# The score order of the attention rows moved from a pass over z and two small matmuls into VectorE's 32x32 turns

**Trace summary.** How to read it: one execution, slowest core, us unless ns; L and a number is a source line. 1 busy time by engine, 2 the same in 40 slices (tenths; PEclk the granted TensorE clock), 3 DMA queues, 4 the chain that set the end, 5 groups by cost and what they waited for, 6 DMA issues and landing times.

```text
span 1175.0 us, 23015 instructions
## 1 busy us (share of the span) xinstructions
PE 1153.3 (98%) x6266; PEld 998.4 (85%) x6266; DVE 852.2 (73%) x1641; ACT 497.3 (42%) x741; POOL 607.3 (52%) x1084
## 2 busy tenths in 40 slices
PE   7999999999999999999999999999999999999996
PEld 7888888888888888888888888888888888888885
DVE  6665575665665686878877877877877778778785
ACT  6534334333342474344343344344344344344342
POOL 0277777777777630344453444444444444444443
PEclk9999999999999999999999999999999999999999
DMA  8666666667666478988888788788888778788863
GB/s 268 220 213 232 226 216 230 218 220 232 216 222 209 153 223 226 230 217 223 210 220 212 203 221 215 200 218 218 205 214 218 208 211 215 211 210 215 212 175 82
DMA packets 153097, 249.34 MB, mean 212 GB/s; under 512 B 16560, under 2 KB 111664, under 8 KB 153072
## 3 DMA queue, kind: packets, MB, share of 16 engines
q1 hardware_dynamic: 148560, 236.71, 72.9%
q0 software_dynamic: 4512, 12.33, 3.2%
HBM read 160.89 MB, written 20.97 MB: 155 GB/s over the span
## 4 chain that ended last, share of the span: by engine, by line
PE 94%; DVE 2%; ACT 1%; DMA 1%; issue 1%; POOL 0%; SPq 0%; ACTq 0%; DVEq 0%; POOLq 0%
PE o_bank L476 20%; PE o_bank L584 19%; PE s_pair L413 11%; PE s_pair L414 11%; PE s_pair L415 11%; PE o_bank L479 10%; PE o_bank L589 10%; ACT z_raw L718 1%; DMA dealt<-scores 1%; DVE x1T_split L822 0%; PE t_bank L447 0%; PE t_bank L572 0%; SPq L365 0%; DMA x_raw<-in_xT 0%; ACT x1T_split L708 0%
## 5 line engine op out<-in xcount | busy, mean ns | idle before, releaser
L1227 POOL TENSOR_TENSOR pT_split<-pT,pT_split 128x512 fp32r<-128x512 f32 x125 | 162.4, 1299 | 334.2 <-ACT pT_split L760 333.4
L476 PE MATMUL o_bank<-rhs_split,a_split 128*128 128x512 f32 x1024 | 321.7, 395 | 0.0
L760 ACT ACTIVATE pT_split<-pT 128x512 fp32r<-128x512 f32 x250 | 144.5, 625 | 250.9 <-DVE pT L982 163.2
L584 PE MATMUL o_bank<-rhs_split,pT_split 128*128 128x512 f32 x1024 | 247.0, 392 | 0.0
L822 DVE TENSOR_TENSOR pT_split<-pT,pT_split 128x512 fp32r<-128x512 f32 x125 | 156.6, 1253 | 113.2 <-ACT pT_split L760 110.3
L479 PEld LDWEIGHTS o_bank<-rhs_split,a_split 128*128 128x128 f32 x1024 | 192.4, 188 | 45.5
L686 ACT ACTIVATE a_split<-a_raw 128x1024 fp32r<-128x1024 f32 x128 | 135.7, 1062 | 207.7 <-DMA a_raw<-in_adjT 167.8
L584 PEld LDWEIGHTS o_bank<-rhs_split,pT_split 128*128 128x128 f32 x1024 | 189.6, 188 | 37.8
L753 ACT ACTIVATE scores<-scores,exp_bias 128x1024 f32<-128x1024 f32 x128 | 146.2, 1144 | 158.7 <-DVE exp_bias L975 158.7
L479 PE MATMUL o_bank<-rhs_split,a_split 128*128 128x256 f32 x1024 | 201.2, 278 | 0.0
L413 PE MATMUL s_pair<-x1T_split,z_tile 128*128 128x512 f32 x512 | 200.1, 391 | 0.0
(11 more groups left out here) (113 smaller groups left out, 1104.7 us busy)
## 6 DMA issues: line engine op xcount, KB each, us to landing
a_raw<-in_adjT SPq DMA_DIRECT2D x128, 512.0 KB, 5.9
dealt<-scores SPq DMA_DIRECT2D x512, 128.0 KB, 3.4
adj_ring<-in_adj SPq DMA_DIRECT2D x126, 512.0 KB, 4.7
z_scratch<-z_stage SPq DMA_DIRECT2D x32, 256.0 KB, 3.3
z_tile<-z_scratch SPq DMA_DIRECT2D x32, 256.0 KB, 4.0
x_raw<-in_xT SPq DMA_DIRECT2D x8, 512.0 KB, 4.2
resid<-in_x SPq DMA_DIRECT2D x32, 128.0 KB, 2.2
x_scratch<-normed POOLq DMA_DIRECT2D x32, 128.0 KB, 2.2
```

The source lines that it names most:

```text
L476: pe.matmul(o_bank[slot][:, :], a_split[:, slot, c, HI, cols], rhs_split[:, jt, :, :], start=(jt == 0), stop=False)
L584: pe.matmul(o_bank[slot][:, :], pT_split[:, piece % 4, HI, k, :], rhs_split[:, piece * GT + k, :, :], start=(piece == 0 and k == 0), stop= ...
L1227: pool.tensor_tensor(pT_split[:, PP * c % 4, LO], turned[:, 0:GT], pT_split[:, PP * c % 4, HI].bitcast(F32), ALU.subtract).then_inc(pT_lo_ ...
```

**Old kernel.**

- time, median of 3: 1178.26 us (1177.65 to 1178.27)
- the profiled execution's own time: 1176.71 us
- its span: 1175.0 us
- TensorE (PE) busy: 1153.3 us, 98%
- its weight loads (PEld): 998.4 us, 85%
- VectorE (DVE) busy: 852.2 us, 73%
- ScalarE (ACT) busy: 497.3 us, 42%
- GpSimd (POOL) busy: 607.3 us, 52%
- VectorE busy from 476 to 1150 us: 527.57 us of 674 us
- granted TensorE clock over the span: 0.998
- chain that ended last: PE 94%, DVE 2%, ACT 1%; of it the pass that adds z's bias (L718) 1%

**Computes.**

```python
def L0(x, adj, W, b):
    return relu((adj @ x) @ W.T + b)

def L1(x, adj, Wq, bq, Wk, bk, Wv, bv):
    q, k, v = x @ Wq.T + bq, x @ Wk.T + bk, x @ Wv.T + bv
    a = q @ k.T / sqrt(256) + adj + adj
    return softmax(a, axis=-1) @ v

x = layernorm(x + L0(x, adj, W, b))
x = layernorm(x + L1(x, adj, Wq, bq, Wk, bk, Wv, bv))
```

**Change tried.**

- The turn: VectorE writes the four quadrants' columns interleaved, `(w i q)` in place of `(w q i)`. The elements of one 32-run then lie four words apart in `pT` in place of side by side. Everything behind the turn, the result too, is now in score order.
- `adj`, `adjT` and the residual `x` are laid out on the host so that the first layer's rows come out in score order; the result is put back on the host.
- The row sums are reduced by VectorE straight from what ScalarE summed; the 32 products with `to_tile` and the one of c with `to_score` are gone, with both matrices.
- z is rounded to HI by one ScalarE pass from PSUM that adds the bias (before: a biasing pass that reordered, then a rounding pass), and its LO is made by VectorE from PSUM, bias included.

```diff
-                    act.activation(z_raw[:, half, :].rearrange("p (w i s) -> p s w i", w=GT, s=QUADS),
-                                   banks[half].rearrange("p (w s i) -> p s w i", w=GT, s=QUADS),
-                                   ACT.Identity, bias=bz_col[:, half:half + 1]).then_inc(z_biased, 1)
-                    act.wait_ge(z_biased, HALVES * g + half + 1)
-                    act.activation(z_stage[:, slot, HI, half], z_raw[:, half, :], ACT.Copy).then_inc(zv_hi, 1)
+                    act.activation(z_stage[:, slot, HI, half], banks[half], ACT.Identity,
+                                   bias=bz_col[:, half:half + 1]).then_inc(zv_hi, 1)
...
-            def z_lo(i, slot):
+            def z_lo(i, slot, banks=s_bank):
...
-                    lo_part(z_stage[:, slot, LO, half], z_raw[:, half, :], z_stage[:, slot, HI, half]
-                            ).then_inc(zv_ready, 1)
+                    dve.scalar_tensor_tensor(out=z_stage[:, slot, LO, half], in0=banks[half],
+                                             scalar=bz_col[:, half:half + 1],
+                                             in1=z_stage[:, slot, HI, half].bitcast(F32),
+                                             op0=ALU.add, op1=ALU.subtract).then_inc(zv_ready, 1)
...
-            def move_sums(t, slot):
-
-                pe.wait_ge(p_ready, SC * (t + 1))
-                need(pe, sum_found, t - 1)
-                pe.matmul(t_bank[slot][:, 0:SC], to_tile[:, :], row_sum_of[:, slot, :],
-                          start=True, stop=True).then_inc(sum_moved, 1)
...
-            pe.wait_ge(c_summed, GROUPS)
-            pe.matmul(t_bank[1][:, SC:SC + TILES], to_score[:, :], c_raw[:, :], start=True, stop=True
-                      ).then_inc(c_moved, 1)
...
                 turned = turned or pT
-                dve.transpose(turned[:, :, :].rearrange("p w (q i) -> p q w i", q=QUADS),
+                dve.transpose(turned[:, :, :].rearrange("p w (i q) -> p q w i", q=QUADS),
                               dealt[:, c % DR].rearrange("p q (w i) -> p q w i", i=S)
                               ).then_inc(pT_raw, 1)
...
             def invert_sum(t, slot):
-                dve.wait_ge(sum_moved, t + 1)
-                dve.tensor_reduce(row_sum[:, :], t_bank[slot][:, 0:SC], AX_X, ALU.add).then_inc(sum_found, 1)
+                dve.wait_ge(p_ready, SC * (t + 1))
+                dve.tensor_reduce(row_sum[:, :], row_sum_of[:, slot, :], AX_X, ALU.add).then_inc(sum_found, 1)
...
-            dve.wait_ge(c_moved, 1)
-            dve.tensor_scalar(c_all[:, :], t_bank[1][:, SC:SC + TILES], c_const[:, :], None, ALU.add
+            dve.wait_ge(c_summed, GROUPS)
+            dve.tensor_scalar(c_all[:, :], c_raw[:, :], c_const[:, :], None, ALU.add
                               ).then_inc(c_ready, 1)
...
+    def key_order(a):
+        return a.reshape(SC, WC, QUADS, S, -1).transpose(0, 2, 1, 3, 4).reshape(a.shape)
+
     x, adj = tile_order(x), tile_order(adj)
     adj_tiled = tile_order(adj.T).T
+    adj_keys = key_order(score_order(adj_tiled.T)).T
...
-        "x": np.ascontiguousarray(x.reshape(TILES, P, D)),
+        "x": np.ascontiguousarray(score_order(x)).reshape(TILES, P, D),
 
         "adjT": np.ascontiguousarray(
-            adj_tiled.reshape(TILES, P, AC, JA, P).transpose(0, 4, 2, 3, 1)).reshape(TILES, P, AC, ACW),
-        "adj": np.ascontiguousarray(bank_order(score_order(adj))).reshape(TILES, P, N),
+            score_order(adj_tiled).reshape(TILES, P, AC, JA, P).transpose(0, 4, 2, 3, 1)).reshape(TILES, P, AC, ACW),
+        "adj": np.ascontiguousarray(bank_order(score_order(adj_keys))).reshape(TILES, P, N),
```

More of the change, by code:

```diff
@@ L66, with two_layers @@
 AX_X = mybir.AxisListType.X
-def two_layers(nc, xT, x, adjT, adj, w0T, wq, wk, wvT, b0, bq, bk, bv, eye, to_tile_in,
-               to_score_in, out):
+def two_layers(nc, xT, x, adjT, adj, w0T, wq, wk, wvT, b0, bq, bk, bv, eye, out):
     z_dram = nc.dram_tensor("z_scratch", (TILES, P, 2, HALVES, P), F32, kind="Internal").ap()
@@ L91, in two_layers @@
     ident = at("ident", [P, P], F32, R_SPLIT)
-    to_score = at("to_score", [P, P], F32, R_SPLIT + KB // 2)
     u_all = at("u_all", [P, D], F32, R_SPLIT + KB)
@@ L101, in two_layers @@
     z_stage = at("z_stage", [P, 2, 2, HALVES, BANK], F32R, R_WORK + 8 * KB)
-    z_raw = at("z_raw", [P, HALVES, BANK], F32, R_WORK + 24 * KB)
     b0_all = at("b0_all", [P, D], F32, R_WORK + 36 * KB)
@@ L124, in little @@
         return t
-    to_tile = little("to_tile", [P, P])
     resid = little("resid", [P, 2, D])
@@ L200, in two_layers @@
         c_summed = sem("c_summed")
-        c_moved = sem("c_moved")
         c_ready = sem("c_ready")
         zv_product = sem("zv_product")
-        z_biased = sem("z_biased")
         zv_hi = sem("zv_hi")
@@ L224, in two_layers @@
         pv_done = sem("pv_done")
-        sum_moved = sem("sum_moved")
         sum_found = sem("sum_found")
@@ L284, in _ @@
             sp.dma_start(bk_col[:, :], bk).then_inc(const_loaded, 16)
-            sp.dma_start(to_tile[:, :], to_tile_in).then_inc(const_loaded, 16)
             for slot in range(2):
@@ L297, in _ @@
             sp.dma_start(ident[:, :], eye).then_inc(order_loaded, 16)
-            sp.dma_start(to_score[:, :], to_score_in).then_inc(order_loaded, 16)
             with sp.Fori(1, TILES // 2) as i:
@@ L451, in _ @@
             pe.wait_ge(w_loaded, 48)
-            pe.wait_ge(const_loaded, 80)
+            pe.wait_ge(const_loaded, 64)
             for h in range(HALVES):
@@ L489, in _ @@
             aggregate(TILES - 1, 1, True, range(AC // 2))
-            pe.wait_ge(order_loaded, 32)
+            pe.wait_ge(order_loaded, 16)
             pe.wait_ge(w_ready, 3)
@@ L610, in step @@
                 score(*ahead, 3)
-                move_sums(t, slot)
                 attend(i, slot, 0, chunks=2)
@@ L622, in first_step @@
                 attend(0, 0, 0)
-                move_sums(0, 0)
                 attend(0, 0, 1)
@@ L634, in last_steps @@
                 attend(i, 0, 0)
-                move_sums(2 * i, 0)
                 for c in range(1, SC):
@@ L638, in last_steps @@
                 attend(i, 1, 0)
-                move_sums(2 * i + 1, 1)
                 for c in range(1, SC):
@@ L943, in _ @@
             group(GROUPS // 2 - 1, 0)
-            z_lo(GROUPS // 2 - 1, 1)
+            z_lo(GROUPS // 2 - 1, 1, o_bank)
             def add_adj(i, slot, c):
@@ L1146, in _ @@
         def _(pool):
-            pool.wait_ge(const_loaded, 80)
+            pool.wait_ge(const_loaded, 64)
             def newton(n, slot):
@@ L1285, in column @@
         return np.ascontiguousarray(np.asarray(b).reshape(HALVES, P).T)
-    to_tile = score_order(np.tile(np.eye(P, dtype=np.float32), (TILES, 1)))[:P].copy()
     arrays = {
         "xT": np.ascontiguousarray(x.reshape(GROUPS, BANK, HALVES, P).transpose(0, 3, 2, 1)),
-        "x": np.ascontiguousarray(x.reshape(TILES, P, D)),
+        "x": np.ascontiguousarray(score_order(x)).reshape(TILES, P, D),
         "adjT": np.ascontiguousarray(
-            adj_tiled.reshape(TILES, P, AC, JA, P).transpose(0, 4, 2, 3, 1)).reshape(TILES, P, AC, ACW),
-        "adj": np.ascontiguousarray(bank_order(score_order(adj))).reshape(TILES, P, N),
+            score_order(adj_tiled).reshape(TILES, P, AC, JA, P).transpose(0, 4, 2, 3, 1)).reshape(TILES, P, AC, ACW),
+        "adj": np.ascontiguousarray(bank_order(score_order(adj_keys))).reshape(TILES, P, N),
         "w0T": features_first(L0_gnn_W),
@@ L1304 @@
         "eye": np.eye(P, dtype=np.float32),
-        "to_tile": to_tile,
-        "to_score": np.ascontiguousarray(to_tile.T),
     }
@@ L1314 @@
     r = run_bass_kernel_spmd(nc, [{f"in_{name}": a for name, a in arrays.items()}], core_ids=[0])
-    return np.ascontiguousarray(r.results[0]["out"].reshape(SC, WC, QUADS, S, D).transpose(0, 2, 1, 3, 4)).reshape(N, D)
+    return np.ascontiguousarray(r.results[0]["out"].reshape(SC, WC, S, QUADS, D).transpose(0, 3, 1, 2, 4)).reshape(N, D)
```

**After the run.** The kernel now needs 3.4% more time.

The changed kernel takes 1217.22 us (median; 1215.68 to 1218.48) against 1177.95 us for the kernel before: ratio 1.0336, 95% interval 1.0323 to 1.0349, so 39.3 us slower.

The account below looks back on a forecast made before the run. TensorE, busy throughout, bounded the old 22.2 us step; VectorE would set 25.2 us. Losing 90 us in steps and 3 in last tiles, less 5 in z, gave 1266 us, lowered to 1255 us for a smaller surcharge; range 1166 to 1275 us.

Parts of the forecast that it names:

- The row sums' products and z's dearer pass save about 10 us where TensorE sets the pace.: Removals: 32 row-sum products on TensorE, 5 to 9 us, and ScalarE passes over z, 5 us; together about 10 us, giving 1168 us.
- the 5 us forecast: Groups of z: dropping a 0.63 us ScalarE pass and half of a 1.19 us one per half of z saves 5 us.
- The strided turn becomes dearer like ScalarE's strided pass, about twice as long.: VectorE's turn in the attention: written with a four-word step, 1242 ns becomes about 2.3 us, 4.3 us more per step.
- the sum (1266 us): Whole kernel: 90 us lost in some 30 steps, 3 more in the last tiles, less 5 in z's groups, giving 1266 us.
- a smaller surcharge: VectorE's turn: its surcharge may be a little smaller than ScalarE's, so 1255 us was said instead of 1266 us.
- Of VectorE's two waits only 1.3 us can be used up.: VectorE's step: of idle times 1.30 and 2.57 us, some 1.3 us each is rounding and stays; about 1.3 us is usable.
- The row sums' gain is then worth nothing.: Attention steps: once VectorE sets the pace at 25.2 us, removing the 32 row-sum products from TensorE gains nothing.
- VectorE's throughput, not the turn's latency, sets the pace.: Attention step: VectorE's work of 22.2 + 4.3 - 1.3 = 25.2 us sets the pace, 3 us more in some 30 steps.
- the case in which the turn costs nothing: Strongest opposing case: the 32x32 turn's writes cost the same at any step, only removals remain, 1168 us; faster was given 0.36.

**Why the kernel became slower, and why by half of what was forecast.**

The main cause, shown: the change made VectorE's 32x32 turn (its transpose of 128x1024 float32 of the attention's p in blocks of 32x32) write each element four words behind the last, and it takes 2013 ns where it took 1242 ns side by side. There are four turns in each of 32 steps. VectorE, which had some slack beside a TensorE that was always busy, has none left and sets the step: 23.65 us in place of 22.18 us. With the turn alone written side by side again, which leaves the reordering out, the changed kernel took 1163.64 us instead of 1217.22 us; with the strided turn alone put into the kernel before, that took 1223.61 us against 1177.08 us.

Step by step:

- **"The row sums' products and z's dearer pass save about 10 us where TensorE sets the pace."** Right in kind, a quarter too small: 13.4 us were measured without the strided turn. TensorE's first product of the last group of z began at 439.13 us, with the turn strided or not, in place of 444.09 us, so the groups gave the 5 us forecast, but perhaps not by ScalarE's passes alone. TensorE had waited there for VectorE's LO parts (3.4 us in five waits for the one of the group's input, from 386 to 460 us) and VectorE for ScalarE's rounding of z (8.7 us); and VectorE's LO of z fell from 1281 to 746 ns, which the forecast did not count. Which of the two gave how much is not separated. The step fell from 22.18 to 21.95 us, 0.23 us in each of some 30 steps, 7 us. The lead over the kernel before was 5.1 us at the first tile's maximum, 12.7 us at the last one's and 13.2 us at the end of the spans.
- **"The strided turn becomes dearer like ScalarE's strided pass, about twice as long."** Right in kind and mis-sized, and this is the main error. From a pass that took 1185 ns with that step and 633 ns without it, 2.3 us were inferred for the turn, a surcharge near 1.07 us; it is 0.77 us. Four turns cost 3.08 us per step and not 4.3 us: 1.2 us in each of some 30 steps, about 37 of the 49 us by which the sum (1266 us) was too high. A ratio measured on one engine was carried over to another instruction of another engine. The ratio itself was also too large, as the 1185 ns pass read PSUM and the 633 ns one SBUF: the changed kernel's pass from PSUM, with the same bias, takes 689 ns, a factor of 1.72, by which a turn would take 2.14 us (an estimate; the measured turn is 1.62 times as long). The forecast of 1255 us took 11 us off the sum for a smaller surcharge, with no row for how much.
- **"Of VectorE's two waits only 1.3 us can be used up."** Right. Waits of 1.30 and 2.57 us became 1.30 and 1.30 us: behind a turn stand two roundings of 0.62 us, and that part is no slack although the engine idles. The spare 1.27 us had been ScalarE waiting for TensorE (87.8 us in all in the kernel before, nothing in the changed one).
- **A term left out.** One of VectorE's LO parts of p in each step began 0.13 us behind one of GpSimd and lasted 1.73 us (1.62 to 1.75 us in the others), until 0.55 us behind GpSimd's end; as the turns moved, it begins 0.47 us behind and lasts 1.38 us. With it the step comes out: 22.2 + 3.08 - 1.27 - 0.35 = 23.66 us. The steps that these terms were read from take 22.22 and 23.56 us, and the mean of the changed kernel's is 23.65 us, so the sum is good to 0.1 us. The forecast had 25.2 us.
- **"The row sums' gain is then worth nothing."** Right: with the strided turn the step is 23.66 us with these products and 23.65 us without them. The gain of 13.4 us shrinks to 1223.61 - 1217.22 = 6.4 us, and 4.8 us of it are there at the first tile's maximum (458.8 against 454.0 us).
- **"VectorE's throughput, not the turn's latency, sets the pace."** This was implied in the sum, and it held. With VectorE's LO part of the turned p cut to a quarter of its elements and the turns left at 2017 ns, the time fell from 1217.22 to 1178.80 us, and TensorE's wait for the roundings behind the turns from 41.0 to 2.5 us. A delay by the turn's latency alone would have stayed. VectorE sets the step there too, 22.32 us, as the cut saved 1.6 us of VectorE's time per step.

The range of the forecast, 1166 to 1275 us, reached from the case in which the turn costs nothing to beyond its own sum; that 1217 us lies in it says little, and the mechanism is what the runs bear out.

The whole, between the same steps of the two profiled executions: the changed kernel is 3.6 us ahead at the third tile's maximum (495.80 against 499.38 us), 38.6 us behind at the last one's (1179.68 against 1141.05 us), so it loses 42 us in 29 steps, and 2.4 us more behind it: 41.0 us between the spans (1216.0 and 1175.0 us).

A step of two words is free and one of four is not: written two words apart, with even one dimension more in the pattern, a turn takes 1243 ns, and four words apart 2013 ns. Why is not shown beyond these sizes. The Trainium skill, page "SBUF — State Buffer", section "Specifications (TRN2)", has lines of 16 bytes that want two hits each for full bandwidth; by that rule the two-word step is free and the four-word step pays, and both rows agree. A note in the same page's section "Door 1: The DMA port swizzle (why `[64,N]` ≈ `[32,N]`)" gives four float32 as a step that is still free; for a write of VectorE the measured 0.77 us decides against it.

**What to carry to other kernels.**

A permutation is not free because it rides on an access pattern: look at how many bytes lie between two neighbouring accesses, and give the strided side to an operation that runs seldom (16 passes over z) and not to one that runs 128 times on the engine that comes next behind the busiest in its stage. When an engine off the critical path gets dearer, write down its program over one step and take out only the waits that are not the latency of its own result; what remains is its slack, and past it each 0.1 us counts in every step. Undoing one line of a mixed change can keep its gains: here 13.4 us of gain were hidden under 53.6 us of loss, though the order that the strided turn made must then be made elsewhere, and no run prices that.

**What the runs showed of the hardware.**

- VectorE's 32x32 turn of 128x1024 float32 takes 1242 ns writing with a step of one word, 1243 ns with two and 2013 ns with four: 0.75 ns more per element. ScalarE's pass with a step of four words takes 1.19 us for 512 elements against 0.69 us (from PSUM, with the bias) side by side.
- A VectorE subtraction with both inputs in SBUF waited for a GpSimd one that had begun, at both sizes seen. With 512 elements it takes 0.68 us all but alone (beginning 0.05 us before GpSimd's ends) and 1.36 to 1.38 us when it begins about 0.47 us behind the start of a GpSimd one of 1.29 us, as three of the four in a step of the changed kernel do. VectorE's LO of z, one of whose two tensor inputs now lies in PSUM, took 0.74 to 0.75 us also where a GpSimd operation of 2.40 us ran beside it; with both inputs in SBUF it had taken up to 2.46 us there. From the timeline of the kernel with the shortened LO part:

```profile
710.30 1.29 POOL L1202 TENSOR_TENSOR pT_split<-pT,pT_split 128x512 fp32r<-128x512 f32 x1 [4.18 <-ACT pT_split L732]
710.78 0.96 DVE L794 TENSOR_TENSOR pT_split<-pT,pT_split 128x128 fp32r<-128x128 f32 x1 [1.30 <-ACT pT_split L732]
```

The quarter-size part began inside GpSimd's 1.29 us and ended 0.15 us behind it (711.74 against 711.59 us), as the full-size part ends 0.54 to 0.56 us behind it; where no GpSimd operation ran beside it, the same part took 273 ns:

```profile
L794 DVE TENSOR_TENSOR pT_split<-pT_last,pT_split 128x128 fp32r<-128x128 f32 x3 | 0.8, 273 | 0.0
```

So cutting its elements to a quarter saved only a third of its time. The Trainium skill, page "SBUF — State Buffer", section "🔬 SBUF: two separate sides", calls the ports that VectorE and GpSimd share an exclusive lock that holds for a whole instruction. The rows agree nearly: what is left behind GpSimd's end, 0.15 us and 0.55 us, is some 0.12 us less than the same part takes alone, 0.27 us and 0.68 us.
